# LayerNorm vectors and bias vectors taken apart, and another order of calls in the first block and in the end, in a float32 transformer kernel on one core

**Trace summary.** How to read it: one execution, slowest core, us unless ns; L and a number is a source line. 1 busy time by engine, 2 the same in 40 slices (tenths; PEclk the granted TensorE clock), 3 DMA queues, 4 the chain that set the end, 5 groups by cost and what they waited for, 6 DMA issues and landing times.

```text
span 1164.8 us, 20404 instructions
## 1 busy us (share of the span) xinstructions
PE 1121.8 (96%) x7111; PEld 1016.3 (87%) x7111; DVE 863.0 (74%) x2015; ACT 736.9 (63%) x1565; POOL 636.4 (55%) x511
## 2 busy tenths in 40 slices
PE   6998989999999999999999999999999999999997
PEld 5797879999999999999999999999999998788996
DVE  5865757777777777777777777777777776767898
ACT  3556576666666666666666666666666666476654
POOL 2214655555555555556565655565556555666764
PEclk9998999999999999999999999999999999999999
DMA  5001131212122112211221212121212111230102
GB/s 169 1 28 28 29 100 37 51 43 58 41 50 59 38 38 55 64 37 37 51 64 38 48 44 59 38 54 43 60 37 51 37 42 37 64 100 1 37 1 72
DMA packets 46301, 56.53 MB, mean 49 GB/s; under 512 B 5941, under 2 KB 29177, under 8 KB 46201
## 3 DMA queue, kind: packets, MB, share of 16 engines
q1 hardware_dynamic: 45368, 54.19, 18.7%
q10 hardware_dynamic: 832, 1.05, 0.3%
HBM read 17.47 MB, written 4.19 MB: 19 GB/s over the span
## 4 chain that ended last, share of the span: by engine, by line
PE 89%; DVE 5%; ACT 2%; issue 2%; POOL 1%; DMA 0%; SPq 0%; POOLq 0%; DVEq 0%; ACTq 0%
PE ps_m L423 56%; PE ps_s L423 22%; PE ps_t L548 11%; DVE acc L1574 1%; PE ps_m L606 1%; DVE pT_lo L1541 0%; DVE ps_s L1534 0%; DMA work<-in_L_ffn_bk 0%; PE ps_m L463 0%; DVE rows L1466 0%; DVE acc L1456 0%; ACT pT_hi L1048 0%; ACT hT_hi L958 0%; DVE work L1495 0%; DVE stats L1413 0%
## 5 line engine op out<-in xcount | busy, mean ns | idle before, releaser
L2047 POOL TENSOR_TENSOR work<-work,rope 128x512 f32<-128x512 f32 x128 | 166.5, 1301 | 232.6 <-DMA work<-work 232.6
L1541 DVE TENSOR_TENSOR pT_lo<-ps_t,pT_hi 128x512 fp32r<-128x512 f32 (+3 forms) x408 | 210.9, 551 | 45.9 <-ACT pT_hi L1048 43.7
L1048 ACT ACTIVATE pT_hi<-ps_t 128x512 fp32r<-128x512 f32 (+3 forms) x408 | 183.0, 489 | 71.8 <-PE ps_t L548 71.5
L1534 DVE CUSTOM_DVE_ANT_0 ps_s<-ps_s,causal 128x128 f32<-128x128 f32 (+7 forms) x272 | 203.5, 767 | 10.9 <-PE ps_s L423 8.5
L2058 POOL TENSOR_TENSOR qk_lo<-work,qk_hi 128x512 fp32r<-128x512 f32 x128 | 162.8, 1292 | 23.0 <-ACT qk_hi L1005 23.0
L2051 POOL TENSOR_TENSOR work<-work 128x512 f32<-128x512 f32 x128 | 167.4, 1308 | 10.1
L1574 DVE SCALAR_TENSOR_TENSOR acc<-ps_m,rinv,acc 128x256 f32<-128x256 f32 x272 | 118.6, 478 | 63.1 <-PE ps_m L423 63.0
L999 ACT ACTIVATE work<-ps_m,bqk 128x512 f32<-128x512 f32 x128 | 88.8, 694 | 111.3 <-PE ps_m L423 111.3
L1041 ACT ACTIVATE prob_b<-ps_s,nmax 128x640 f32<-128x640 f32 (+3 forms) x136 | 130.3, 958 | 25.7 <-DVE nmax L1534 22.3
L423 PE MATMUL ps_s<-qk_hi 128*128 128x384 f32 (+5 forms) x384 | 140.8, 367 | 0.8 <-ACT prob_b L1041 0.5
L1495 DVE SCALAR_TENSOR_TENSOR work<-ps_m,bqk,rope 128x512 f32<-128x512 f32 x128 | 95.5, 746 | 55.1 <-ACT work L999 54.8
(11 more groups left out here) (194 smaller groups left out, 2838.8 us busy)
## 6 DMA issues: line engine op xcount, KB each, us to landing
work<-work SPq DMA_DIRECT2D x256, 128.0 KB, 2.3
acc<-in_L_attn_x SPq DMA_DIRECT2D x8, 256.0 KB, 6.9
wst<-in_L_ffn_wq SPq DMA_DIRECT2D x16, 128.0 KB, 2.5
wst<-in_L_ffn_wk SPq DMA_DIRECT2D x16, 128.0 KB, 2.4
wst<-in_L_ffn_wv SPq DMA_DIRECT2D x8, 256.0 KB, 2.9
wo_st<-in_L_ffn_wo SPq DMA_DIRECT2D x16, 128.0 KB, 2.1
x_rows<-acc SPq DMA_DIRECT2D x4, 512.0 KB, 3.4
wst<-in_L_ffn_we SPq DMA_DIRECT2D x8, 256.0 KB, 2.7
```

The lines of the kernel that those rows point to most:

```text
L1048: act.activation(pT_hi[:, slots, cols], t_bank(u, i, j)[:, 0:size * P].rearrange("p (j q) -> p j q", q=P), ACT.Copy).then_inc(t_hi.sem, t_ ...
L1534: dve.tensor_tensor_reduce(s, s, causal[:, T - (i + 1) * P:T], -1.0, ABOVE_ALL, ALU.add, ALU.min, accum_out=nmax[:, u % 2, i:i + 1]).then_ ...
L1541: dve.tensor_tensor(pT_lo[:, slots, cols], t_bank(u, i, j)[:, 0:size * P].rearrange("p (j q) -> p j q", q=P), pT_hi[:, slots, cols].bitcas ...
L2047: pool.tensor_tensor(qs[:, x % 2, :], qs[:, x % 2, :], sin_t[:, c * CH:(c + 1) * CH], ALU.mult).then_inc(sin_done.sem, sin_done.up(u, x))
```

**Timings so far.**

| what | value |
| --- | --- |
| median of 3 runs | 1168.22 us (1165.38 to 1168.91) |
| the profiled execution's own time | 1166.87 us |
| its span in the trace | 1164.8 us |
| TensorE busy (PE) | 1121.8 us, 96% |
| TensorE weight loads (PEld) | 1016.3 us, 87% |
| VectorE busy (DVE) | 863.0 us, 74% |
| ScalarE busy (ACT) | 736.9 us, 63% |
| GpSimd busy (POOL) | 636.4 us, 55% |
| chain that ended last: PE, DVE, ACT | 89%, 5%, 2% |
| mean granted clock of TensorE | 0.994 |

**Computes.**

```
x = layernorm(x + attn(x))      # attn: one head, width 256, causal, T = 1024; its layernorm has gamma, beta
x = layernorm(x + ffn(x))

def ffn(h):                     # D = 256, 16 heads of 128, 4 experts of 256, top 2
    a = attention(layernorm(h)*ln1_w + ln1_b, wq, bq, wk, bk, wv, bv, wo, bo)   # rope, causal
    h = h + a
    return h + moe(layernorm(h)*ln2_w + ln2_b, w_gate, we1, be1, we2, be2)      # exact gelu
```

**Change tried.** The ten loads of short vectors, which shared one semaphore and one staging tile, become two sets: six of the LayerNorms (12 rows) and four of the biases (56 rows), each with its semaphore, its transpose and its copy. In `start()` and `ends()` of all five engines calls change places. The calls themselves, their number and `head(u)` stay the same, apart from one more small transpose. The lists below are cut to the stretches that are spoken of.

```diff
-        vec_st = work[:, 4, 0:P]
+        norm_st, bias_st = work[:, 4, 0:P], work[:, 4, P:2 * P]
...
-            def vectors():
+            def vectors(m):
-                out = take_bank("vec")
-                pe.wait_ge(vec_ld, 16 * 10)
-                pe.transpose(out[:, 0:VEC_ROWS], vec_st[0:VEC_ROWS, :],
-                             ident[0:VEC_ROWS, 0:VEC_ROWS]).then_inc(vec_mm, 1)
+                out = take_bank("vec", m)
+                if m == 0:
+                    pe.wait_ge(norm_ld, 16 * 6)
+                else:
+                    pe.wait_ge(bias_ld, 16 * 4)
+                n = (NORM_ROWS, VEC_ROWS - NORM_ROWS)[m]
+                pe.transpose(out[:, 0:n], (norm_st, bias_st)[m][0:n, :], ident[0:n, 0:n]).then_inc(vec_mm, 1)
...
@@ TensorE, start() @@
                 fold_weight(0)
                 fold_weight(1)
-                vectors()
+                vectors(0)
+                ln_transpose(0, 0)
                 fold_weight(2)
-                ln_transpose(0, 0)
                 fold_product(3)
                 fold_product(4)
+                vectors(1)
                 project_q(0, 0)
                 project_q(0, 1)
                 project_v(0, 0)
+                ln_transpose(0, 1)
                 scores(0, 0)
-                ln_transpose(0, 1)
...
                 project_v(1, 3)
                 project_q(2, 0)
-                transposes(1, 5)
                 scores(1, 7)
                 ln_transpose(2, 1)
+                transposes(1, 5)
                 project_q(2, 1)
...
@@ ScalarE, start() and ends() @@
+                load_norm(4, 'L0_ffn_ln2_w')
+                load_proj()
+                load_norm(10, 'L0_ffn_ln2_b')
                 load_weights(0)
-                load_vec(2, 2, 'L0_ffn_ln1_w')
-                load_vec(8, 2, 'L0_ffn_ln1_b')
+                load_norm(2, 'L0_ffn_ln1_w')
+                load_norm(8, 'L0_ffn_ln1_b')
+                high_proj()
+                high_fold(0)
                 load_weights(1)
-                load_proj()
-                load_vec(10, 2, 'L0_ffn_ln2_b')
-                load_vec(4, 2, 'L0_ffn_ln2_w')
-                high_fold(0)
...
+                high_p(LAST - 1, 4)
                 add_bias(LAST, 2)
+                high_qk(LAST, 1)
+                exponent(LAST - 1, 6)
                 add_bias(LAST, 3)
-                high_qk(LAST, 1)
-                high_p(LAST - 1, 4)
...
@@ VectorE, start() @@
                 ln_stats(0, 0)
+                ln_stats(0, 1)
                 low_fold(0)
                 low_fold(1)
-                copy_vectors()
+                copy_vectors(0)
                 ln_apply(0, 0)
-                ln_stats(0, 1)
+                low_fold(2)
                 split_first(0)
-                low_fold(2)
                 low_fold(3)
+                low_fold(4)
+                copy_vectors(1)
                 ln_apply(0, 1)
-                low_fold(4)
...
-                row_max(1, 6)
+                low_values(1, 3)
                 row_max(1, 7)
-                low_values(1, 3)
-                low_p(1, 5)
...
@@ SyncE, start() @@
-                load_vec(6, 2, 'L0_attn_beta')
                 load_x(0, 0)
+                load_norm(6, 'L0_attn_beta')
+                load_norm(0, 'L0_attn_gamma')
                 load_x(0, 1)
+                load_be1()
                 load_qk_weights(0, 0)
-                load_vec(0, 2, 'L0_attn_gamma')
-                load_vec(20, HEADS, 'L0_ffn_bv')
-                load_vec(36, HEADS, 'L0_ffn_bq')
-                load_be1()
-                load_vec(52, HEADS, 'L0_ffn_bk')
+                load_bias(8, 'L0_ffn_bv')
                 load_rope()
+                load_bias(24, 'L0_ffn_bq')
```

More of the change, by code:

```diff
@@ L71 @@
 END_JOB = 6
-VEC_ROWS = 68
+VEC_ROWS, NORM_ROWS = 68, 12
 class Event:
@@ L221, in build @@
         op_ld = sem("op_ld")
-        vec_ld = sem("vec_ld")
+        norm_ld = sem("norm_ld")
+        bias_ld = sem("bias_ld")
         vec_mm = sem("vec_mm")
@@ L412, in take_bank @@
                         empty = None
-                        pe.wait_ge(bob_done if kind == "bob" else vec_done, 1)
+                        pe.wait_ge(bob_done if kind == "bob" else vec_done, 1 + sum(key))
                     else:
@@ L658, in start @@
                 project_v(0, 1)
+                scores(0, 3)
                 project_q(0, 2)
-                scores(0, 3)
+                transposes(0, 0)
                 project_q(0, 3)
-                transposes(0, 0)
                 transposes(0, 1)
@@ L678, in start @@
                 project_q(1, 0)
+                transposes(0, 6)
                 project_q(1, 1)
-                transposes(0, 6)
                 project_q(1, 2)
@@ L688, in start @@
                 first_outputs(0, 1, 1)
+                transposes(1, 0)
                 scores(1, 3)
-                transposes(1, 0)
+                project_v(1, 0)
                 transposes(1, 1)
-                project_v(1, 0)
-                transposes(1, 2)
                 scores(1, 4)
                 scores(1, 5)
+                transposes(1, 2)
                 project_v(1, 1)
@@ L713, in start @@
                 first_outputs(1, 1, 0)
+                scores(2, 0)
+                scores(2, 1)
+                transposes(1, 7)
+                scores(2, 2)
                 project_q(2, 3)
-                scores(2, 0)
-                transposes(1, 7)
+                scores(2, 3)
                 project_v(2, 1)
-                scores(2, 1)
-                scores(2, 2)
                 project_v(2, 2)
-                scores(2, 3)
                 first_outputs(1, 1, 1)
+                transposes(2, 0)
                 scores(2, 4)
                 project_q(3, 0)
+                transposes(2, 1)
                 scores(2, 5)
+                scores(2, 6)
+                transposes(2, 2)
                 project_v(2, 3)
[L727 to L730, removed]
                 transposes(2, 3)
@@ L739, in start @@
                 out_project(2, 0, 1)
+                scores(2, 7)
                 project_q(3, 3)
+                transposes(2, 5)
                 project_v(3, 0)
-                transposes(2, 5)
+                transposes(2, 6)
                 scores(3, 0)
-                transposes(2, 6)
                 scores(3, 1)
                 ln_transpose(3, 1)
+                scores(3, 2)
                 transposes(2, 7)
-                scores(3, 2)
+                project_v(3, 1)
                 scores(3, 3)
-                project_v(3, 1)
                 outputs(2, 1)
@@ L791, in ends @@
                 transposes(LAST - 2, 1)
+                project_q(LAST - 1, 0)
+                transposes(LAST - 2, 2)
                 scores(LAST - 2, 5)
-                transposes(LAST - 2, 2)
+                scores(LAST - 2, 6)
                 out_project(LAST - 3, 1, 0)
@@ L807, in ends @@
                 transposes(LAST - 2, 5)
+                project_q(LAST - 1, 3)
                 scores(LAST - 1, 0)
-                project_q(LAST - 1, 3)
-                transposes(LAST - 2, 6)
-                transposes(LAST - 2, 7)
                 scores(LAST - 1, 1)
                 scores(LAST - 1, 2)
+                transposes(LAST - 2, 6)
                 project_v(VALUES - 1, 3)
+                transposes(LAST - 2, 7)
+                scores(LAST - 1, 3)
                 outputs(LAST - 2, 1)
                 transposes(LAST - 1, 0)
-                scores(LAST - 1, 3)
+                transposes(LAST - 1, 1)
                 project_q(LAST, 0)
+                out_project(LAST - 2, 1, 0)
                 scores(LAST - 1, 4)
-                transposes(LAST - 1, 1)
+                scores(LAST - 1, 5)
                 transposes(LAST - 1, 2)
-                out_project(LAST - 2, 1, 0)
-                scores(LAST - 1, 5)
                 transposes(LAST - 1, 3)
                 project_q(LAST, 1)
-                scores(LAST - 1, 6)
                 out_project(LAST - 2, 1, 1)
                 outputs(LAST - 1, 0)
+                scores(LAST - 1, 6)
                 transposes(LAST - 1, 4)
@@ L838, in ends @@
                 ln_transpose(4, 0)
+                scores(LAST, 2)
                 transposes(LAST - 1, 7)
-                scores(LAST, 2)
+                gate_logits(0, 0)
+                out_project(LAST - 1, 0, 1)
+                ln_transpose(4, 1)
                 scores(LAST, 3)
-                out_project(LAST - 1, 0, 1)
-                gate_logits(0, 0)
-                ln_transpose(4, 1)
                 outputs(LAST - 1, 1)
                 transposes(LAST, 0)
-                transposes(LAST, 1)
                 gate_logits(0, 1)
                 scores(LAST, 4)
+                transposes(LAST, 1)
                 transposes(LAST, 2)
+                scores(LAST, 5)
                 out_project(LAST - 1, 1, 0)
-                scores(LAST, 5)
                 transposes(LAST, 3)
```

(199 more changed lines are left out.)

241 lines of the change are left out of this document (115 added, 126 removed).

**Forecast.** TensorE, busy for 96% of the span, was taken to bound the kernel. Terms of 0.5 + 1.9 + 1.7 + 1.5 + 0.8 = 6.4 us, less 1.4 us, gave 5 us less, 1163.2 us, range 1156.5 to 1170.

**After the run.** The edit hardly moved the run time (-0.25%).

| | before | after |
| --- | --- | --- |
| median, 12 runs each | 1168.57 us (1165.38 to 1172.12) | 1165.92 us (1164.03 to 1167.73) |
| ratio after / before | | 0.9975, 95% interval 0.9963 to 0.9987 |
| span of the profiled execution | 1164.8 us | 1163.0 us |
| TensorE busy | 1121.8 us | 1116.9 us |
| last TensorE matmul starts | 1157.16 us | 1153.62 us |

What follows compares the result with a forecast made beforehand.

Steps and rivals of the forecast that it cites:

- TensorE bounds the kernel: Whole kernel: TensorE is busy for 96% of the span, and the middle, which the change leaves alone, has few gaps.
- The start: At the first transpose of short vectors: most of a 4.7 us wait for the last bias load comes back, net gain 0.5 us.
- The late issue of the attention's weights: At the start: a cost inside the net 0.5 us, the weights issued as ScalarE's fourth load and not first; no own size.
- The two other costs that were named: At the start: second LayerNorm's statistics, 1.32 us, ahead of the folds' low parts; first projection waits for the last fold's low part.
- The gap near 105 us: Near 105 us: TensorE's wait for v_lo behind a row maximum goes, 1.9 us, and 1.7 us of clock comes back.
- The term of the wait: Near 105 us: VectorE's new list has v_lo ahead of a row maximum of 1.23 us, which saves about 1.9 us.
- The term of the clock: Behind the gap near 105 us: lowered clock costs 3.4 us of full clock, of which half is counted, 1.7 us.
- The wait near 1015 us: Near 1015 us: pT_lo's 2.5 us wait shrinks as ScalarE does a high part before a rope result; 1.5 us, clock 0.8 us.
- New gaps from the other swaps: No place given: some hundred other swaps may open new gaps, for which 1.4 us is taken back.
- The way to the other side: Slower case: two new gaps of 2 to 3 us, each with a 3.4 us clock drop, start loses 1 us; about 1173 us.
- the three outcomes: Whole kernel's time: faster by over 0.3% at 0.58, within 0.3% at 0.25, slower by over 0.3% at 0.17.

**Why the prediction was right, and where it was not.**

The main cause of the measured gain, 0.25% or 2.9 us, is TensorE's clock in the kernel with the new `start()`: its stretches at the lower level became rarer, while the order of calls as a whole saved nothing. Over the runs that have the clock on record, (1 - granted clock) x span fell from 7.5 us to 5.2 us, by 2.2 us before rounding, and the rest of the span is 1158.1 and 1158.4 us, the same within the scatter. Part of either figure lies behind TensorE's last matmul and costs nothing, 2.4 and 2.9 us by one profile each; without it the clock costs 2.7 us less and the order of work 0.8 us more, as an estimate. The new `start()` alone, with the old end, gave 1165.80 us and a ratio of 0.9979, with 5.1 us for the clock. The new end alone gave 1.0003 and the old 7.6 us.

The size of this share is less sure than its sign. The new start alone and the new end alone were timed together with these 31 runs of the kernel before, whose median is 1167.22 us. The changed kernel was timed with 12 others, 1168.57 us, which give the 2.9 us and have no clock on record; against the 31 the changed kernel's spans are 1.9 us shorter on average and its times 1.5 us. And among 52 runs of the kernel before, one with 1 us more of the clock's part had a span 0.76 us longer, so that the 2.2 us are worth about 1.7 us by this estimate.

In the two profiled executions it is one stretch: before, the clock ran at half, 1.2 GHz, for 6.83 us from 105.3 us on, behind a gap of TensorE, and after it did not. TensorE's busy time up to the head loop fell from 166.3 to 163.0 us, by 3.3 us, which is half of 6.83, while its idle time rose by 0.8 us. "TensorE: Matmul & The Clock Gate" in the Trainium skill (Terms) puts the penalty at the throttled time times the part of the clock that is missing; by that it would be 3.4 us, and the trace agrees.

Point by point:

- **TensorE bounds the kernel, and the head loop is left alone.** Right. From unit 4 to unit 31 the two traces took 765.2 and 765.1 us, of which TensorE stood still for under 0.1 us. The very end it does not bound: from the start of its last matmul 7.6 us of VectorE's work and the stores are left before, and 9.4 us after.
- **The start: the wait of 4.7 us for the last bias load goes, most of it comes back, a net gain of 0.5 us.** This step failed: up to the first projection it was a loss of 4.1 us. The late issue of the attention's weights had been named, but only their first part; the last third stood behind a ScalarE copy that needed the first part, and was issued at 10.5 us. TensorE waited 9.4 and 2.0 us for them (5.0 us before), and the first projection began at 23.8 and not at 19.7 us. The two other costs that were named did come, with 0.9 us for the bank behind the second LayerNorm's statistics and 1.1 us for the last fold's low part. With ScalarE's loads in the old order the first projection began 3.3 us earlier again, and over ten runs the part of the span outside the clock's fell by 2.8 us, to 1155.6; the clock's part was 1.4 us more, 6.6 us. The split in itself, with nothing reordered, changed nothing (0.9998). The old wait put back into the new start cost 0.9 us by the medians, 1166.74 against 1165.80, which is within the two intervals.
- **Units 2 and 3, the last ones written out before the head loop: no term of the sum.** Here the order of calls did save time, 2.3 us from unit 2 to unit 4 (69.6 to 67.3), of which 1.9 us is idle time of TensorE. It was the same with the old wait put back, and it was absent with the split alone (69.6 us), so it belongs to the order and not to the split. With 4.3 us between the first projection and unit 2 (101.4 to 97.1 us), of which 3.4 us are the stretch of half clock that is absent, it more than makes up for the late weights in this trace.
- **The gap near 105 us, 1.9 us for the wait and half of the clock's 3.4 us.** The wait for v_lo, the low part of the values, did shrink, 1.9 to 0.4 us, but 2.2 us of waiting for GpSimd's low part of the LayerNorm stands behind it: TensorE's idle time from 93 to 121 us rose from 3.3 to 3.9 us. The term of the wait failed. The term of the clock, at 1.7 us, came out near the 2.2 us of all runs, but by luck: the cause that was given for it, a shorter gap, did not come about. And with that one swap alone on the kernel before (VectorE makes the low part of the values ahead of a row maximum), ten runs took 1168.12 us, no gain, and 7.0 us for the clock.
- **The wait near 1015 us for a low part of the probabilities: 1.5 us, and 0.8 us of clock.** This term failed. Two gaps of 1.2 and 1.3 us replaced one of 2.5, and the stretch of half clock is 3.41 us in both traces.
- **New gaps from the other swaps, 1.4 us taken back.** Too little, and in the wrong place. The last units were 2.4 us shorter in the trace, but VectorE, which is busy for nearly all of the time from 1100 us on, came to the end with 3.0 us more left to do: TensorE's last matmul began 3.5 us earlier and the kernel ended only 1.8 us earlier. By the run with the new end alone, the whole end is worth nothing, 1.0003 (0.9992 to 1.0014).
- **The way to the other side, about 1173 us.** It did not come, and its sum does not give that time: two gaps of 2 to 3 us, 3.4 us of clock for each and 1 us at the start come to 11.8 to 13.8 us, which on the kernel before gives 1180 to 1182 us.

So the forecast of 5 us less was 1.7 times too large, for terms that were counted as saved waits and were waits moved to another releaser. The range, 1156.5 to 1170, held the time, and that is partly luck: a loss of 4.1 us at the start stood against gains in units 2 and 3 and in the clock that no term had for their cause. Of the three outcomes the likeliest by the forecast, faster by over 0.3% at 0.58, did not come; 0.25% lies within 0.3%, which had 0.25.

What stays open: which of the calls in `start()` makes the stretches of half clock rarer. With ScalarE's loads in the old order the clock's part is 6.6 us, with the old wait put back 6.0, against 5.1 and 5.2, with standard errors of 0.2 to 0.6 us. The changed kernel and the new start alone have the same gaps near 105 us, 0.6 us apart in time, and the clock fell behind them in one profile and not in the other; whether the time at which TensorE gets to its gaps matters is not shown, as no run separates it from chance.

**What to carry to other kernels.**

Before a wait is counted as saved, look for the releaser that ends next behind it: at 105 us it was 2.2 us of GpSimd behind 1.9 us of VectorE. Where an engine's list holds both DMA issues and waits, a load behind a wait is as late as the wait; here that was a part of 4 us at the start. When a difference is under half a per cent and TensorE bounds the kernel, split the spans of many runs into the clock's part and the rest before an order of calls is praised for it, take out what the clock withheld behind the last matmul, and find out which engine ends last before time is looked for on another.

**What the runs showed of the hardware.**

- The clock fell to half, 1.2 GHz, behind short gaps in some executions and not in others. Before, it fell at 105.3 us, behind gaps of 0.7 and 1.9 us (at 98.9 and 103.2 us), and was at 0.53 and 0.79 in the next two windows of 5 us. After, gaps of 0.4, 0.45, 2.25 and 0.8 us between 103.9 and 114.3 us left it at 1.00. With the new start() alone the same 0.4, 0.45 and 2.24 us, 0.6 us later, had it at 0.66 from 110 to 115 us. With one swap on VectorE a gap of 2.7 us left it at 1.00 too.
- The same kernel before ran with a mean granted clock between 0.989 and 0.997, and from 1165.4 to 1172.1 us, in 31 runs. With the new start() alone it was 0.995 to 0.996, and 1163.8 to 1166.9 us.
- Half of the stretch at half clock is what it cost where TensorE had work: 6.83 us of it, 3.3 us more busy time. Behind the last matmul it cost nothing.
- At the start the mean granted clock leaves out a slow stretch. Until 16.3 us a matmul of 128x256 took 0.41 us, as in the recorded stretch at half clock near 1018 us, and from 16.7 us on 0.28 us, while the windows give a clock of 1.00 for both. In the changed kernel the step came at 20.5 us. So this stretch is in none of the figures for the clock's part.

```profile
15.46 0.41 PE L423 MATMUL ps_m<-pT_hi 128*128 128x256 f32 x1
...
18.87 0.28 PE L423 MATMUL ps_m<-pT_hi,pT_lo 128*128 128x256 f32 x1
...
1018.43 0.41 PE L423 MATMUL ps_m<-wo_lo,oT_hi 128*128 128x256 f32 x1
```
